# Idle keys of a merge moved by SyncE transfers, and FFN matmuls in double pieces at every second spot

### What is the reference?

```python
# per image: x is (4096, 256)
corr = x3 @ x3.T / 256                       # (4096, 4096)
s = -sort(-corr, axis=-1)                    # every row sorted, descending
pooled = s[:, ranks]                         # 256 ranks of each row
x = x + pooled
t = layernorm(x)
# a graph attention over 1,048,576 edges gives gates g for each token, and
for ei in range(4):                          # 4 experts, 256 -> 512 -> 256
    out += g[..., None] * (gelu(t @ W1[ei] + b1[ei]) @ W2[ei] + b2[ei])
x = x + out
```

### What was edited?

The copies of the edge keys leave VectorE: SyncE begins two DMA transfers (one for each edge) per merge, kind of edge and half, 32 a pair, when VectorE's first stage of the merge has finished that half, and VectorE waits for them at the stage that needs them. The stores of the expert outputs and of the table go from SyncE's queue to ScalarE's. The FFN's pieces on TensorE are put two by two behind every second spot (7 in place of 13 of each 36 ticks; 18 in place of 34 a pair), and the two Gelus of an "up" pair follow one and two half ticks later.

```diff
-QUIET = range(3, 16)
+QUIET = range(3, 16, 2)
-PIECES = ["turn", "table"] + [(what, e, n) for e in range(EXPERTS) for what in ("up", "down") for n in range(HC)]
+PIECES = ["turn", "table"] + [(what, e, n) for e in range(EXPERTS) for what in ("up", "down") for n in range(0, HC, 2)]
...
             h = spot(first + n)
-            put(on_pe, h, r, what)
             if what in ("turn", "table"):
+                put(on_pe, h, r, what)
                 put(on_act, h + 2, r, what)
-            elif what[0] == "up" and what[2] % 2:
-                for m in (what[2] - 1, what[2]):
-                    put(on_act, h + (m % 2 + 1 if what[2] == 1 else m % 2), r, ("hidden", what[1], m))
-            elif what[0] == "down" and what[2] == HC - 1:
-                put(on_act, h + 1, r, ("out", what[1]))
-                times[what[1]] = h + 1
-            if what == "table":
-                times["table"] = h + 2
+                if what == "table":
+                    put(on_act, h + 4, r, "store table")
+                times[what] = h + 2
+                continue
+            for m in (what[2], what[2] + 1):
+                put(on_pe, h, r, (*what[:2], m))
+                if what[0] == "up":
+                    put(on_act, h + 1 + m % 2, r, ("hidden", what[1], m))
+            if what[0] == "down" and what[2] == HC - 2:
+                put(on_act, h + 2, r, ("out", what[1]))
+                put(on_act, h + 4, r, ("store", what[1]))
+                times[what[1]] = h + 2
...
+            def carry(i, p, which, h):
+
+                source, target = (keys[n % 2][:, h * M:(h + 1) * M] for n in (first_of(p), first_of(p) + 1))
+                sp.wait_ge(sorted_, (i * N_FULL + first_of(p)) * 2 + (h + 1))
+                for edge in range(2):
+                    sp.dma_start(edges_of(target, p, which)[:, :, edge, :], edges_of(source, p, which)[:, :, edge, :]
+                                 ).then_inc(carried[which][h], 16)
...
+            for i in range(PAIRS + 1):
+                for s, (p, k) in enumerate(STAGES[:N_FULL]):
+                    if i < PAIRS and p == k:
+                        for which, h in ((0, 0), (0, 1), (1, 0), (1, 1)):
+                            carry(i, p, which, h)
+                    if i > 0 and s == ADD_AT:
+                        store_x2(i - 1)
+                    if i > 0 and s == NORM_AT:
+                        load_x2(i - 1)
+                    if s == NORM_AT and (i + 2) % PAIRS_OF_IMAGE == 0 and (i + 2) // PAIRS_OF_IMAGE < IMAGES:
+                        load_image((i + 2) // PAIRS_OF_IMAGE)
...
-            def carry(source, target, to, p, which, i, s):
-
-                dve.wait_ge(sorted_, (i * N_FULL + (s + 1)) * 2)
-                nc.vector.tensor_copy(edges_of(target[:, 0:to], p, which),
-                                      edges_of(source[:, 0:to], p, which)).then_inc(carried, 1)
...
-                            if h == 0 and k in (p // 4, p // 16):
-                                dve.wait_ge(carried, i * N_CARRIED + carried_before(s))
+                            if k in (p // 4, p // 16):
+                                dve.wait_ge(carried[k == p // 16][h], (i * len(MERGES) + MERGES.index(p) + 1) * 32)
```

More of the change, by code:

```diff
@@ L1441, in pool_rows @@
     fe_copied = [sem(f"fe_copied{s}") for s in range(SLOTS)]
-    sorted_, carried = sem("sorted"), sem("carried")
+    sorted_ = sem("sorted")
+    carried = [[sem(f"carried{which}{h}") for h in range(2)] for which in range(2)]
     tailed = sem("tailed")
@@ L1488, in load_image @@
                 sp.dma_start(b.xnt[:], b.hk_d[:, :, image * M:(image + 1) * M]).then_inc(hk_in, 16)
-            def store_y(i, e):
-                sp.wait_ge(y_copied, i * EXPERTS + (e + 1))
-                sp.dma_start(of(y_p[:, :, e], i), ys[:]).then_inc(y_out, 16)
+            def carry(i, p, which, h):
[4 more added lines that the diff above has]
+                                 ).then_inc(carried[which][h], 16)
             def store_x2(i):
@@ L1502, in load_x2 @@
                 sp.dma_start(x2[:], of(x_p, (i + 1) % PAIRS)).then_inc(resid_in, 16)
-            def store_table(i):
-                sp.wait_ge(tab_copied, i + 1)
-                sp.dma_start(of(tab_p, i), tab[:]).then_inc(tab_out, 16)
             sp.dma_start(b.xnt[:], b.hk_d[:, :, 0:M]).then_inc(hk_in, 16)
@@ L1700, in sparse @@
                     dve.wait_ge(sorted_, (i + 1) * 2 * N_FULL)
-                    dve.wait_ge(carried, (i + 1) * N_CARRIED)
                 else:
@@ L1770, in sort @@
                         last.then_inc(sorted_, 1)
[L1771 to L1774, removed]
                     if after_first and s == ADD_AT:
@@ L1844, in expert_out, with store_table, store_y @@
                 nc.scalar.activation(ys[:], psum[:, 6:8, 0:D], ACT.Copy).then_inc(y_copied, 1)
+            def store_table(i):
+                act.wait_ge(tab_copied, i + 1)
+                act.dma_start(of(tab_p, i), tab[:]).then_inc(tab_out, 16)
+            def store_y(i, e):
+                act.wait_ge(y_copied, i * EXPERTS + (e + 1))
+                act.dma_start(of(y_p[:, :, e], i), ys[:]).then_inc(y_out, 16)
             def ffn_piece(i, what):
@@ L1848, in ffn_piece @@
                     deviation(i)
+                elif what == "store table":
+                    store_table(i)
+                elif what[0] == "store":
+                    store_y(i, what[1])
                 elif what == "turn":
@@ L1881, in _ @@
                     expert_out(i, e)
+                    store_y(i, e)
         @block.gpsimd
@@ L1954, in segment_max @@
     got_in = of_slots("got_in")
-    spread_ready, turned = of_slots("spread_ready"), of_slots("turned")
+    spread_ready, turned = sem("max_spread_ready"), of_slots("turned")
     best_ready = [sem(f"max_best_ready{n}") for n in range(2)]
@@ L2018, in _ @@
                                             ALU.max).then_inc(best_ready[s % 2], 1)
-                    dve.wait_ge(spread_ready[s], i + 1)
+                    dve.wait_ge(spread_ready, (i + 1) * N + s)
                     dve.wait_ge(got_in[s], (i + 1) * (16 * EQ))
@@ L2031, in _ @@
             rounds = act.value_load(loops_i[0:1, 1:2], min_val=1, max_val=MOST)
+            act.sem_inc(spread_ready, N - 1)
             with act.Fori(0, rounds) as i:
@@ L2041, in _ @@
                                                         bias=got[s][:, q, h:h + 1], scale=MASKED)
-                    last.then_inc(spread_ready[s], 1)
+                    last.then_inc(spread_ready, 1)
         @block.tensor
@@ L2049, in _ @@
                 for s in R:
-                    pe.wait_ge(spread_ready[s], i + 1)
+                    pe.wait_ge(spread_ready, (i + 1) * N + s)
                     pe.wait_ge(best_ready[s % 2], i * (N // 2) + s // 2 if s >= 2 else i * (N // 2))
@@ L2065, in _ @@
                     pool.wait_ge(source_ready, i * N + (s + 1))
-                    pool.wait_ge(spread_ready[s], i)
+                    pool.wait_ge(spread_ready, i * N + s)
                     pool.wait_ge(store_out[s], i * 16)
```

### What did one profiled run look like?

The page is one execution under the profiler, slowest core; times in us unless marked ns, Lnnn a source line. Parts: engine busy times, 40 slices in busy tenths (PEclk is TensorE's granted clock), DMA queues, the critical chain, the costliest instruction groups (busy, mean ns, idle before and its releaser), DMA issues. The chain is left out here.

```text
span 25977.8 us, 619175 instructions
## 1 busy us (share of the span) xinstructions
PE 23098.4 (89%) x255215; PEld 10544.6 (41%) x255216; DVE 23898.1 (92%) x21685; ACT 20330.4 (78%) x26898; POOL 4007.8 (15%) x1536
## 2 busy tenths in 40 slices
PE   2688999999999999999999999999999999964583
PEld 1453344434434433443344334433433443423583
DVE  8883999999999999999999999999999999996535
ACT  1577888888888888888888888888888888856810
POOL 0002999990000000000000000000000000005600
PEclk6899999999999999999999999999999999986755
DMA  2000000000000000000000000000000000001104
GB/s 90 20 2 18 6 7 8 8 7 7 8 13 7 8 7 7 7 7 7 14 7 8 7 7 7 8 7 14 7 7 7 7 7 8 7 7 18 18 10 159
DMA packets 410197, 383.17 MB, mean 15 GB/s; under 512 B 185732, under 2 KB 367504, under 8 KB 405712
## 3 DMA queue, kind: packets, MB, share of 16 engines
q1 hardware_dynamic: 323362, 295.61, 3.6%
q0 software_dynamic: 49024, 10.52, 0.5%
q10 hardware_dynamic: 35120, 38.02, 0.4%
HBM read 188.29 MB, written 155.66 MB: 13 GB/s over the span
## 5 line engine op out<-in xcount | busy, mean ns | idle before, releaser
L1813 ACT ACTIVATE z<-psum 128x1024 f32<-128x1024 f32 x11286 | 11309.9, 1049 | 1170.7 <-PE psum L1557 1150.6
L1557 PE MATMUL psum<-z,net 32*32 32x512 f32 (+2 forms) x142272 | 10888.5, 600 | 174.4 <-issue 102.7
L1720 DVE TENSOR_TENSOR arena<-arena 128x1024 f32<-128x1024 f32 (+9 forms) x4906 | 10098.4, 2058 | 399.8 <-ACT arena L1809 395.8
L1721 DVE TENSOR_TENSOR arena<-arena 128x1024 f32<-128x1024 f32 (+9 forms) x4906 | 10094.9, 2058 | 0.0
L1557 PE MATMUL psum<-cst,net 32*32 32x512 f32 (+2 forms) x70720 | 6627.0, 601 | 65.5 <-issue 30.7
L1813 ACT ACTIVATE cst<-psum 128x1024 f32<-128x1024 f32 x5610 | 5917.5, 1055 | 44.7 <-PE psum L1557 40.3
L1557 PEld LDWEIGHTS psum<-z,net 32*32 32x32 f32 (+2 forms) x142272 | 2794.2, 112 | 6251.0 <-issue 6116.2
L2071 POOL DMA_INDIRECT arena<-table_d,arena x752 | 774.1, 1029 | 17939.3 <-DVE arena L1995 17732.1
L1901 POOL DMA_INDIRECT sorted_d<-word_s,place_s x768 | 3226.4, 4201 | 249.9 <-issue 232.2
L1557 PEld LDWEIGHTS psum<-cst,net 32*32 32x32 f32 (+2 forms) x70720 | 1694.0, 112 | 3360.7 <-issue 3161.8
L1551 PE MATMUL psum<-rows,arena 128*128 128x256 f32 x8192 | 1953.6, 393 | 152.4 <-ACT arena L1809 52.0
(11 more groups left out here) (252 smaller groups left out, 13171.9 us busy)
## 6 DMA issues: line engine op xcount, KB each, us to landing
y_d<-ys SPq DMA_DIRECT2D x256, 256.0 KB, 2.1
arena<-y_d SPq DMA_DIRECT2D x64, 1024.0 KB, 5.5
arena<-in_x SPq DMA_DIRECT2D x34, 512.0 KB, 5.1
x<-in_x SPq DMA_DIRECT2D x65, 256.0 KB
xnt_d<-arena SPq DMA_DIRECT2D x32, 512.0 KB, 3.1
hk_d<-arena SPq DMA_DIRECT2D x32, 512.0 KB, 4.3
arena<-hk_d SPq DMA_DIRECT2D x4, 4096.0 KB, 13.6
x_d<-x SPq DMA_DIRECT2D x64, 256.0 KB, 2.6
```

The costliest lines, as they stand in the source:

```text
L1557: last = nc.tensor.matmul(bank[to:to + width, to_bank, :], b.net[rr, first:first + width], flat[rr, chunk * BANK:(chunk + 1) * BANK], star ...
L1720: nc.vector.tensor_tensor(hi_out, hi_in, lo_in, ALU.max)
L1721: return nc.vector.tensor_tensor(lo_out, hi_in, lo_in, ALU.min)
L1813: last = nc.scalar.activation(flat, bank, ACT.Abs)
```

### How long did it take before?

| | before |
|---|---|
| timed, median of 3 | 25983.9 us |
| profiled execution, its time / its span | 25979.5 / 25977.8 us |
| busy: TensorE / VectorE / ScalarE / GpSimd | 23098.4 / 23898.1 / 20330.4 / 4007.8 us |
| granted TensorE clock, 9,000 to 15,000 us | 0.99 |
| busy of the DMA engines, same stretch | 0.03 |
| ScalarE's copies in a row, start to start (12,049 us on) | 0.91 us |
| one FFN piece on TensorE, start to the next tick's start | 1.06 us |
| the last piece of one expert to that of the next (12045.27 to 12072.89): 8 pieces, 24 ticks | 27.62 us |

### What did the forecast say?

VectorE and the tick chain were taken as level at about 328 us a pair; double pieces add 13 us, less slack 11 us a pair, 700 us in all, shrunk somewhat to 26,500 us, range 25,750 to 26,880.

### Did it help?

Change in run time: +1.8%.

The changed kernel took 26439.9 us (median of 4 runs, 26428.4 to 26449.25) against 25984.86 us before: ratio 1.0176, 95% interval 1.0161 to 1.0191, slower by 455 us. All of it lies in the sorting stage. VectorE's add of the residual comes once a pair of row tiles.

A forecast was written before the change was run, and what follows sets the result against it.

The forecast's parts named there:

- What bounded the kernel: Between 9,000 and 15,000 us: VectorE's merges and TensorE's ticks with ScalarE's copies both run at about 328 us a pair.
- the tick chain: TensorE's ticks with ScalarE's copies in the sorting stage; seemed to have about 2 us of slack per pair.
- The transfers land in time and cost little: Edge-key transfers replacing VectorE's copies: about three half stages to land, so few waits for them expected.
- The double pieces lengthen the loop between TensorE and ScalarE: A tick waits for its slot's last copy; some 14 loops a pair add 13 us, less slack 11, 700 us in all.
- the loop's 7.85 us in place of 6.9: Average six-tick loop with a double piece (2.12 us), Gelus or bias included, against two single pieces with their ticks.
- 14 loops a pair: Count of double-piece loops assumed per pair of row tiles, adding 13 us a pair before the slack.
- the strongest rival: Tick chain freed, waits at pieces (0.4 to 0.6 us each) vanish, about 25,580 us; chance of faster 0.25.
- The rival, fewer changes of tile size: On TensorE, fewer such changes and earlier Gelus free the tick chain: about 25,580 us; chance of faster 0.25.

### Why was the prediction right, and which of its terms were off?

**What bounded the kernel: right.** The prediction took VectorE (327.7 us of work in 329.1 us a pair) and the tick chain (TensorE's ticks and ScalarE's copies) to be at nearly the same pace, the chain with about 2 us of slack a pair. With the transfers but single FFN pieces, VectorE freed of 7.3 us a pair, the time fell by 98 us (25990.6 to 25893.0) and the pair took 327.76 us: the slack was 1.4 us. So taking work from the busiest engine (99.6% in the steady stretch) was worth a fifth of its size.

**The transfers land in time and cost little: right on the whole.** Without the double pieces the kernel with the transfers is faster, and with them the transfers leave the pair where it is (336.57 us with them, 336.62 us without). One thing had not been said: the next image's load stands in SyncE's fixed order ahead of some transfers, and SyncE stood 107.5 us at such a load's wait for TensorE. VectorE waited for transfers three times, 137.2 us in all in the changed kernel, once 92.7 us. With VectorE ahead of the chain by so much, no such cost shows in the time; what it costs with single pieces (98.4 us of such waits) was not measured by itself.

**The double pieces lengthen the loop between TensorE and ScalarE: right, and the main cause.** With the double pieces alone, and VectorE's copies as they were, the kernel took 26447.8 us against 25990.6, the whole loss. The reason lies in the way back and forth between the two engines. The three slots have one place each: a tick waits until its slot's last tick has been copied. While TensorE works on a double piece (1.93 us), ScalarE runs dry, and then it starts again only 1.19 us behind the next tick. The next piece comes six ticks later, and the sixth tick needs the third copy of the new row. So the piece, the tick's way to the copy, two copies, the way back and one tick (1.93 + 1.19 + 2 x 0.91 + 1.19 + 1.02 = 7.15 us) stand in a row, plus 0.72 us where two Gelus come between. Moving only these Gelus to a later place took the stretch from one up piece to the next from 7.87 to 7.14 us, with the same matmuls on TensorE; of the whole kernel it took off 54 us only (26385.6 us), as TensorE then waited for the late Gelus at the down pieces. With a single piece every three ticks the same loop has room, as a copy is not needed until after the next piece, and the stretch is 3.20 us. From its predecessor's last piece to its own last, an expert's FFN (eight or four stretches, the median of each, those with ticks of the correlation left out) took 3.93 + 3.20 + 3.21 + 3.80 + 3.70 + 3.21 + 3.33 + 3.20 = 27.58 us with single pieces, waits included, and 7.74 + 7.87 + 7.87 + 7.25 = 30.73 us with double ones.

**The size: the right side, but the loop's terms were too large.** The working gave 13 us a pair for the chain, 11 net of the slack, 700 us in all, which is 1.5 times what was measured; the forecast of 26,500 us, 516 us more than before, came near only because the sum was shrunk by a guess that no row backs. Measured are 8.8 us a pair between single and double pieces (327.76 to 336.57), 7.4 net of the slack, 455 us. The term that was off is the loop's 7.85 us in place of 6.9: a double piece takes 1.93 us, not 2.12, since the matmuls of its two halves follow one another without a gap, and the mean stretch in an expert is 7.68 us, which makes 0.79 us more than two single ones and not 0.95. Over the 14 loops a pair that the prediction assumed this is 11.0 us. A part of the rest is the strongest rival's: it held that waits at the pieces would vanish. They do. In the stretch from 9,000 to 15,000 us TensorE's waits for the turned tokens and the table (17.3 + 14.5 us before, 1.7 us a pair) are gone, which leaves 9.3 us by this estimate, near the 8.8 measured. The prediction had counted the waits inside the experts and left out these. All waits at the pieces came to 77.0 us in the 6000 before and to none after; the loop cost more than they gave back.

**The rival, fewer changes of tile size: does not carry the time.** The Trainium skill, "TensorEngine Tiling (Array Packing)", section "Key Properties", says that a change of the tiling mode drains TensorE. The trace agrees as far as it goes: before the change two 32x32 ticks in a row took 0.88 us, 0.44 each (starts 12039.92 to 12040.80), and the third, with a 128x128 piece behind it, 1.26 us. Double pieces halve such changes, but a time won there would have to be in a stretch that waits for nothing on ScalarE, and each stretch between double pieces holds the loop. That is argued: no run varies the changes of tile size by themselves. What is measured is that the double pieces alone, with these changes halved, cost 457 us.

### What carries over to other kernels?

When two chains are nearly level, measure the slack of the second before lightening the first: here 7.3 us taken from the busiest engine were worth 1.4. Foreign work put into a ring of few slots should come in pieces so short that the partner engine still has finished slots to work on; two short pieces together cost more here than two apart, since behind a long one the partner starts again from nothing and both hand-over times stand in the path. A high busy share hides it; read the starts of successive pieces and the partner's idle time behind each.

### What did the runs show of the hardware that had not been expected?

The transfers within SBUF are cheap. The mean busy share of the DMA engines rose from 0.03 to 0.10 with 32 transfers more a pair. A median of 2.6 us from issue to landing was measured for those of 256 KB, in the view of the transfers of the kernel after:

```profile
arena<-arena SPq DMA_DIRECT2D x286, 256.0 KB, 2.6
```

VectorE was hardly touched by them. Its max and min of the merges have a mean of 2055 and 2054 ns with the transfers and single pieces, against 2058 and 2058 ns before, and of 2048 and 2046 ns in the changed kernel, against 2042 and 2040 ns with the double pieces alone: 0.3% at most, once down and once up. The double pieces alone made these instructions 0.8% shorter (2058 to 2042 ns); why is not shown.

The hand-over from TensorE to ScalarE was the same in nearly all places that were looked at: 1.19 or 1.20 us from the start of a group of sixteen 32x32 matmuls behind a piece to the start of its copy, of which ScalarE's own row shows only idle time; and 0.15 us from the end of a copy (start 12048.44, 1.04 us long) to the start of the tick that waits for it (12049.63), while the wait itself is given as 0.19 us or not at all.
